# Paired operand copies behind an earlier bound spill in eight attention batches, and a reciprocal root moved to VectorE

## The chip, the cores and the metric

The kernel runs on one core of a Trainium2 chip (trn2). The time is the device time of one execution in microseconds (us); the time of a kernel is the median of its executions. The engines are named as in the profile: PE is TensorE (PEld its weight loads), DVE is VectorE, ACT is ScalarE, POOL is GpSimd, SP is SyncE, which here only issues DMA transfers. An engine takes its instructions in order.

## The reference

An image input (8 batches, 64 channels, 128 time steps, 64 columns) is cut into patches, transformed and projected to 64 features; a text input of 77 tokens per batch is embedded by a small tree. Both together give `h`, 8 batches of 1101 rows of 64. Two layers follow, each on the layer norm of `h`:

```python
h = jnp.concatenate([h, _L0_txt_ref(x_txt, ...)], axis=1)
h = h + _L0_attn_ref(_layernorm(h, axis=-1), ...)
h = h + _L0_ffn_ref(_layernorm(h, axis=-1), ...)
```

The first layer (`_L0_attn_ref`) is a long convolution over the rows, a gated product and a layer norm. The second (`_L0_ffn_ref`) is the attention of this study, with 4 heads of 16 features and 4 query sets ("expansions", e) per head:

```python
q = jnp.einsum('bnsd,neod->bneso', sx, wq)
k = jnp.einsum('bnsd,nod->bnso', sx, wk)
scores = jnp.einsum('bnesd,bntd->bnest', q, k) * d ** 0.5 + causal
att = jax.nn.softmax(scores, axis=-1)
```

Behind it come a gate over the expansions, a residual, a layer norm, two small layers and a last gate.

## The kernel before, in words

Stages follow one another on one core. `stage_front` computes the embeddings; at its start SP loads all weights (L275 to L316) and later waits for them by a count of landed loads (`weights`, 16 for each load). `stage_ssm` normalises the rows, runs the convolution on PE (L695) and the rest of the first layer. `stage_ffn_bounded` is the attention, batch after batch. A fourth stage, `stage_ffn_exact`, is for inputs on which the bound used in the third fails; it does not run here.

**The layer norm ahead of the convolution.** `norm_rows` (L600 to L611, called at L792) works on VectorE: sums, mean, squares, variance (L609, with `1/D` and epsilon). Then it signals POOL, which raises the variance to the power -0.5 (L744, tile `stat`, 128 partitions x 72), and waits for that; L611 multiplies the rows by the root into `ut`, from which the convolution is fed.

**A batch of the attention.** The loop is pipelined by hand: `run(p, att, pro, prev)` issues, in 88 steps, the scores and sums of batch p, the preparation ("prologue") of batch p+1 and the end of batch p-1. The 88 steps are four heads of 22 units. Tables in the code (PRO, EPI, ATT, RES and single numbers such as BOUND = 78 and XNORM = 29) say at which step each side job of PE and each piece of work of VectorE and POOL stands. Side jobs use two banks of `psm`; PE waits for a bank that VectorE has emptied, VectorE for one that PE has filled.

The prologue of batch c = p+1, in its order: SP loads the rows of the batch into `hb` (L1600, after the batch before it has been normalised, semaphore `xn_ok`). At step 29 VectorE waits for that load and normalises (L2066 to L2072, `hb` to `xn`, POOL's root in between). From step 38 on PE turns and projects the rows. VectorE splits q and k into three bf16 parts each, `qs` (128 partitions) and `ks` (64 partitions), the last part at step 76. At step 78 VectorE makes the bound `mt` from norms of q and k, one row for each head and expansion.

Then SP, around one batch boundary, in its queue's order (L1611 to L1642):

1. it spills `ks` and `qs` to a DRAM tensor `qk_parts_b` with 3 parts x 320 rows x 1152 columns per batch, in three transfers (L1611, L1615), and waits until they have landed (semaphore `spilled`, L1617);
2. for each head n it copies q and k parts back into operand tiles `qop[:, n]` and `kop[:, n]`: six products of parts (TERMS_Q, TERMS_K) make 96 rows of a contraction, and each product takes 16 partitions. One transfer for q (L1625: 16 partitions, 4 expansions of 1152 columns, 9216 bytes for each partition) and one for k (L1626: 2304 bytes for each partition), so twelve per head. The copies into head n's tiles wait until the batch before has used them (`scored`);
3. with head 0 it now waits for the bound (`bound_ok`, L1629), spills `mt` to `bound_part` (L1630), waits for the landing (L1631, L1632), and with every head copies one row of it into the 97th row of `qop` (L1633, 9 KB into one partition);
4. for each head it copies the padding mask (L1642, four transfers of 36,864 bytes).

After the four heads SP stores the result of an earlier batch (L1647, L1648), and then begins the next `run`: `hb` for the batch after next (L1600), and `hr`, the same rows for the residual (L1605).

PE begins a head when its 13 transfers have landed (`placed[n]`, L1703), and computes scores (L1688, L1690) as products of `kop` and `qop` over 97 rows; ACT takes the exponentials (L1806), POOL masks the diagonal (L1844), PE sums (L1714).

Of the kernel before, what the change touches and what calls it, by code (L numbers as in the profile page):

```python
# [8 lines left out]
I32 = mybir.dt.int32  # L9
ACT = mybir.ActivationFunctionType  # L10
ALU = mybir.AluOpType
AX = mybir.AxisListType
RMAX = bass.bass_isa.ReduceOp.max

P = 128
B, C, T, V = 8, 64, 128, 64
D = 64
# [13 lines left out]
def bcast(ap, n):  # L31

    return bass.AP(ap.tensor, ap.offset, [*[list(x) for x in ap.ap], [0, n]])
# [8 lines left out]
def rows(ap, n):  # L42

    return bass.AP(ap.tensor, ap.offset, [[0, n], *[list(x) for x in ap.ap]])

# [69 lines left out]
def stage_front(nc, t, w, h1d, krev_d):  # L115
# [5 lines left out]
    with ExitStack() as ctx:  # L121
# [105 lines left out]
        with nc.Block() as block:  # L227
            @block.sync
            def _(sp):
# [49 lines left out]
                for n in range(NH):  # L279
                    r = slice(HD * n, HD * n + HD)  # L280
                    o = HD * n
                    sp.dma_start(w.wbd[r, D * n:D * n + D], t["L0_ffn_wq"][n].rearrange("e o d -> d (e o)"), allow_slow_non_contiguous=True).then_inc(weights, 16)
                    sp.dma_start(w.wbd[r, 256 + o:272 + o], t["L0_ffn_wk"][n].rearrange("o d -> d o"), allow_slow_non_contiguous=True).then_inc(weights, 16)
                    sp.dma_start(w.wbd[r, 320 + o:336 + o], t["L0_ffn_wv"][n].rearrange("o d -> d o"), allow_slow_non_contiguous=True).then_inc(weights, 16)
# [5 lines left out]
                sp.dma_start(w.blkq[:], t["c_blkq"]).then_inc(weights, 16)  # L290
# [29 lines left out]
                sp.wait_ge(weights, 16 * 82)  # L320
# [293 lines left out]
def stage_ssm(nc, t, w, h1d, krev_d, h2d):  # L614
# [4 lines left out]
    with ExitStack() as ctx:  # L619
# [21 lines left out]
        s_h, dve, pv, pr = sem("h_loaded"), sem("u_steps"), sem("u_var"), sem("u_rstd")  # L641
# [11 lines left out]
        with nc.Block() as block:  # L653
# [85 lines left out]
            @block.gpsimd  # L739
            def _(pool):  # L740
                pool.memset(mh[:], -0.5).then_inc(mh_ok, 1)
                pool.wait_ge(mh_ok, 1)
                pool.wait_ge(pv, 1)
                pool.tensor_tensor(stat[:, 3], stat[:, 2], mh[:], ALU.pow).then_inc(pr, 1)  # L744
                with pool.Fori(0, D // (2 * HC)) as it:
                    pool.wait_ge(lv, it + 1)
                    pool.sem_inc(side, 1)
                    pool.tensor_tensor(stl[:, 3], stl[:, 2], mh[:, 0:NA], ALU.pow).then_inc(lr, 1)

                def root(q):  # L750
                    c = slice(GQ * q, GQ * q + GQ)
                    pool.wait_ge(fv, q + 1)
                    pool.tensor_tensor(stat[:, 3, c], stat[:, 2, c], mh[:, c], ALU.pow).then_inc(fr, 1)

                def finish(q):
                    pool.wait_ge(scaled, q + 1)
                    pool.tensor_tensor(cut(z, q), cut(sq, q), cut(hl, q), ALU.add).then_inc(h_ok, 1)

                root(0)
                root(1)  # L760
                finish(0)
                root(2)
                finish(1)
                root(3)
                finish(2)

            @block.vector
            def _(v):
# [10 lines left out]
                for n in range(NH):  # L779
# [12 lines left out]
                norm_rows(nc, v, ch, pv, pr, 1, ut[:, :, 2:2 + NA, :].rearrange("p d a b -> p a b d"),  # L792
                          hh[:], sq[:], stat, NG, cut=B)
                ch.wait()
# [58 lines left out]
TERMS_Q = (0, 1, 0, 2, 0, 1)  # L853
TERMS_K = (0, 0, 1, 0, 2, 1)
# [581 lines left out]
def stage_ffn_bounded(nc, w, h2d, out, flag_d):  # L1436
# [13 lines left out]
    mt_d = nc.dram_tensor("bound_part", (B, HE, LP), BF16).ap()  # L1450
    xsrc = lambda b: h2d[b].rearrange("(a p) d -> p a d", p=P)
    with ExitStack() as ctx:
# [53 lines left out]
                 "sums_copied", "logits", "logits_exped", "gate_logits", "gate_exped", "result", "stored", "spilled", "passed",  # L1506
# [3 lines left out]
         summed, acc_free, logit, logit_exp, glogit, gate_exp, result, stored, spilled, passed, pool_passed, sp_passed,  # L1510
# [75 lines left out]
        with nc.Block() as block:  # L1586
            @block.sync
            def _(sp):
# [5 lines left out]
                def run(p, att, pro, prev):  # L1594
# [11 lines left out]
                    if pro:  # L1606
# [9 lines left out]
                        sp.wait_ge(spilled, c * 64 + 64)  # L1616
                        sp.sem_inc(sp_passed, 1)  # L1617
                        for n in range(NH):
# [4 lines left out]
                            for i, (qp, kp) in enumerate(zip(TERMS_Q, TERMS_K)):  # L1623
                                r = slice(HD * i, HD * i + HD)
                                sp.dma_start(qop[r, n], qk[qp, D * n:D * n + D].rearrange("(e o) q -> o e q", o=HD)).then_inc(placed[n], 16)  # L1625
                                sp.dma_start(kop[r, n], qk[kp, 2 * P + HD * n:2 * P + HD * n + HD]).then_inc(placed[n], 16)  # L1626
                            if n == 0:
                                sp.wait_ge(bound_ok, c + 1)
                                sp.sem_inc(sp_passed, 1)  # L1629
                                sp.dma_start(mt_, mt[:]).then_inc(spilled, 16)  # L1630
                                sp.wait_ge(spilled, c * 64 + 80)  # L1631
                                sp.sem_inc(sp_passed, 1)  # L1632
# [23 lines left out]
            def _(pe):  # L1656
# [21 lines left out]
                def scores(p, u):  # L1678

                    n, un = divmod(u, NU)  # L1680
                    if un == 0:
                        pe.wait_ge(placed[n], (p + 1) * (13 * 16))
# [196 lines left out]
            def _(v):  # L1879
# [24 lines left out]
                def empty(p, base, kind, c):  # L1904
# [33 lines left out]
                    elif kind == "feat":  # L1938
# [4 lines left out]
                        if i == 0:  # L1943

                            v.wait_ge(spilled, (p + 1) * 64 + 16)
# [205 lines left out]
def consts():  # L2151
# [13 lines left out]
    for e in range(NE):  # L2165
# [3 lines left out]
        "c_blkq": (heads[:, None, None] + 8 * np.arange(2)[None, :, None]) == np.arange(16),  # L2169
        "c_blkk": (np.arange(D) // 16)[:, None] == np.arange(16) // 4,  # L2170
# [36 lines left out]
```

## Time and profile before

| what | value |
| --- | --- |
| median of 3 executions | 2014.41 us (1975.29 to 2016.61) |
| the profiled execution | 2002.79 us |
| its span in the profile | 2001.0 us |
| granted TensorE clock, mean over the span | 0.785 |
| PE busy | 1461.0 us (73%) |
| PEld busy | 719.0 us (36%) |
| DVE busy | 887.8 us (44%) |
| ACT busy | 727.6 us (36%) |
| POOL busy | 564.5 us (28%) |
| moved by DMA | 142.69 MB, mean 71 GB/s |

How to read it: the span runs from the first to the last instruction of one execution, and the execution's own time is that span and what lies around it. An engine's share is over all stages; what counts is how a stage waits. The granted clock has two levels in the rows, 1.00 (2.4 GHz) and 0.50 (1.2 GHz). Issuing a DMA is shown for a queue (SPq for SP's), with the time that the issue takes, not the transfer. "idle before <-X" gives the time that an engine stood before an instruction and what released it. In a view of windows the DMA share is the mean busy share of the core's 16 DMA engines; it can read slightly over 1 in a short window.

### The profile page before, as it was taken

The numbers are of one execution on the slowest core, as the hardware profiler recorded it, in microseconds if no ns is written. First come the engines' busy times: TensorE is split into PE (matmuls) and PEld (weight loads), VectorE is DVE, ScalarE is ACT, GpSimd is POOL, SyncE is SP. The second block draws the span as 40 slices with busy tenths as digits, with TensorE's granted clock in tenths as the row PEclk, the third lists the DMA queues.
The fourth block names the chain that finished last, engine by engine and source line by source line (L and its number), as shares of the span: only waits on it lengthen the run. The fifth ranks groups of instructions, "written<-read, shape, count | busy, mean of one in ns | idle before, by whom it ended". The sixth has DMA issues, their size and how long they took to land.

```text
span 2001.0 us, 33558 instructions
## 1 busy us (share of the span) xinstructions
PE 1461.0 (73%) x11700; PEld 719.0 (36%) x11700; DVE 887.8 (44%) x1698; ACT 727.6 (36%) x841; POOL 564.5 (28%) x756
## 2 busy tenths in 40 slices
PE   5730454207999239988988989989989988998963
PEld 5310331107995104433433433433433433433321
DVE  1000145544225573544555554654554564473343
ACT  0000000000122005656456456556446455456640
POOL 3677100112102503223323223323213223323321
PEclk9855677558995558989879789988778888788985
DMA  6500671094850235044035026044026026017000
GB/s 109 99 16 16 122 166 13 0 236 180 302 179 12 65 67 86 10 85 67 10 79 79 10 64 94 10 87 71 10 64 94 10 60 98 1 55 105 1 13 6
DMA packets 147147, 142.69 MB, mean 71 GB/s; under 512 B 85096, under 2 KB 112272, under 8 KB 146974
## 3 DMA queue, kind: packets, MB, share of 16 engines
q1 hardware_dynamic: 127934, 133.51, 31.7%
q10 hardware_dynamic: 14720, 4.87, 1.2%
q0 software_dynamic: 4352, 2.43, 0.6%
q8 instruction: 89, 1.46, 0.4%
q14 instruction: 52, 0.43, 0.1%
HBM read 110.57 MB, written 25.44 MB: 68 GB/s over the span
## 4 chain that ended last, share of the span: by engine, by line
PE 36%; DVE 12%; DMA 5%; issue 5%; POOL 4%; SPq 2%; ACT 2%; DVEq 0%; POOLq 0%; ACTq 0%
PE b_pso L1714 11%; PE b_pss L1690 11%; PE b_psm L1741 3%; POOL b_stat L1825 3%; DMA qk_parts_b<-b_qs 2%; PE b_psm L1758 2%; DMA bound_part<-b_mt 2%; PE b_psm L1770 2%; ACT b_pb L1806 2%; PE b_psm L1673 1%; PE b_psm L1753 1%; PE b_psm L1750 1%; DVE b_rq L1948 1%; PE b_psm L1775 1%; DVE b_qs L1946 1%
## 5 line engine op out<-in xcount | busy, mean ns | idle before, releaser
L1806 ACT ACTIVATE b_pb<-b_pss 128x1024 f32<-128x1024 f32 (+2 forms) x736 | 668.2, 937 | 587.0 <-PE b_pss L1690 454.2
L1844 POOL TENSOR_SCALAR_AFFINE_SELECT b_pb<-b_pb 128x256 f32<-128x256 f32 (+1 forms) x544 | 234.4, 449 | 846.8 <-ACT b_pb L1806 840.2
L1714 PE MATMUL b_pso<-b_pb,b_vop 128*32 128x77 f32 (+4 forms) x5376 | 413.3, 422 | 28.7 <-POOL b_pb L1844 27.3
L1690 PE MATMUL b_pss<-b_qop,b_kop 97*128 97x512 bf16 (+3 forms) x1536 | 377.2, 365 | 56.1 <-DMA b_qop<-bound_part 34.3
L1690 PEld LDWEIGHTS b_pss<-b_qop,b_kop 97*128 97x128 bf16 x1536 | 128.3, 108 | 287.4 <-issue 129.8
L1714 PEld LDWEIGHTS b_pso<-b_pb,b_vop 128*32 128x32 f32 x5376 | 121.8, 120 | 230.3 <-issue 143.0
L695 PE MATMUL psc<-tz,ub 128*32 128x128 f32 x2304 | 128.8, 278 | 45.6 <-DVE ub L805 45.6
L695 PEld LDWEIGHTS psc<-tz,ub 128*32 128x32 f32 x2304 | 127.7, 110 | 46.5 <-issue 45.7
L2029 DVE TENSOR_TENSOR b_ofm<-b_pso,b_mk 128x512 f32<-128x512 f32 (+1 forms) x96 | 51.8, 540 | 195.1 <-PE b_pso L1714 192.3
L1825 POOL TENSOR_TENSOR b_stat<-b_stat,b_mh 128x18 f32<-128x18 f32 x34 | 109.1, 3228 | 38.8 <-DVE b_stat L2100 27.3
L355 PE MATMUL psy<-stream,g 128*128 128x512 f32 x128 | 78.3, 739 | 56.5 <-issue 44.8
L1741 PEld LDWEIGHTS b_psm<-w_mixer,b_ofm 128*128 128x128 f32 (+1 forms) x576 | 81.5, 216 | 100.3 <-issue 80.9
L1741 PE MATMUL b_psm<-w_mixer,b_ofm 128*128 128x84 f32 (+1 forms) x576 | 98.1, 315 | 23.1 <-DVE b_ofm L2029 23.1
L1911 DVE COPY b_ot<-b_psm 128x336 f32<-128x336 f32 (+1 forms) x96 | 40.2, 418 | 156.0 <-PE b_psm L1741 155.2
L412 ACT COPY y<-psy 64x512 f32<-64x512 f32 x16 | 9.3, 579 | 203.2 <-issue 101.7
L1758 PE MATMUL b_psm<-b_xt,w_all 65*128 65x384 f32 (+1 forms) x144 | 75.4, 617 | 0.6 <-DVE b_rq L1948 0.3
L362 PE MATMUL pst<-fold,y 128*128 128x64 f32 x128 | 18.4, 311 | 66.4 <-issue 42.7
L1688 PE MATMUL b_pss<-b_qop,b_kop 97*128 97x308 bf16 x288 | 66.1, 313 | 0.0
L355 PEld LDWEIGHTS psy<-stream,g 128*128 128x128 f32 x128 | 28.6, 228 | 102.0 <-issue 98.3
L730 ACT COPY yc<-psc 96x512 f32 x16 | 17.0, 1060 | 132.8 <-PE psc L695 132.8
L452 POOL TENSOR_TENSOR st<-st,mhalf 77x32 f32<-77x32 f32 (+2 forms) x3 | 10.0, 3334 | 174.9 <-DVE st L468 174.9
L449 POOL DMA_INDIRECT go<-to_d,opi x56 | 54.4, 971 | 17.1 <-issue 17.1
(320 smaller groups left out, 1586.0 us busy)
## 6 DMA issues: line engine op xcount, KB each, us to landing
tz<-taps SPq DMA_DIRECT2D x64, 576.0 KB, 4.5
b_qop<-qk_parts_b SPq DMA_DIRECT2D x192, 144.0 KB
stream<-in_x SPq DMA_DIRECT2D x16, 1024.0 KB
qk_parts_b<-b_qs SPq DMA_DIRECT2D x16, 864.0 KB, 5.1
b_kop<-qk_parts_b SPq DMA_DIRECT2D x192, 36.0 KB
b_mk<-b_mskf SPq DMA_DIRECT2D x128, 36.0 KB, 4.0
qk_parts_b<-b_ks SPq DMA_DIRECT2D x8, 432.0 KB, 4.1
h<-h ACTq DMA_DIRECT2D x9, 256.0 KB, 4.1
```

The source lines that it names most:

```text
L355: mm = pe.matmul(psy[:, k, j, :], g[:, r], x[:, k, 8 * j:8 * j + 8, r * V:(r + 1) * V], start=(r == 0), stop=(r == KB - 1))
L449: pool.indirect_dma_start(go[:, b, j, :], None, to_d, bass.IndirectOffsetOnAxis(ap=opi[:, b, j:j + 1], axis=0)).then_inc(s_gath, 16)
L695: mm = pe.matmul(psc[32 * i:32 * i + 32, g, c, :], ub[:, g, c, o:o + 32], tz[:, k, LP - P - P * dl:LP - P * dl], start=(dl == 0), stop=(dl ...
L1688: mm = pe.matmul(pss[:, u % 2, b, 0:NE * w], lhs, qop[:, n, :, q0:q0 + w], start=True, stop=True, skip_group_check=True)
L1690: mm = pe.matmul(pss[:, u % 2, b, col:col + w], lhs, qop[:, n, e, q0:q0 + w], start=True, stop=True, skip_group_check=True)
L1714: mm = pe.matmul(pso[VW * ee:VW * (ee + 1), (3 * n + x) % 2, q0 - QT * x:q0 - QT * x + w], vop[0:r, j, n, :], pb[0:r, slot_, b, cc:cc + w] ...
L1741: mm = pe.matmul(bank()[0:wd, (a - c[0]) * MIXW:(a - c[0] + 1) * MIXW], ofm[:, (3 * n + x) % 2, (a - c[0]) * P:(a - c[0]) * P + wd], mixer ...
L1758: mm = pe.matmul(bank()[0:m, 0:FB], wall[:, g * P:g * P + m], xt[:, x * FB:(x + 1) * FB], start=True, stop=True)
L1806: nc.scalar.activation(pb[:, s % PB, 0:nb, 0:w], pss[:, s % 2, 0:nb, 0:w], ACT.Exp, scale=float(HD) ** 0.5).then_inc(exped, 1)
L1825: pool.tensor_tensor(st[:, 3, lo:hi], st[:, 2, lo:hi], mh[:, lo:hi], ALU.pow).then_inc(rstd, 1)
L1844: ins = pool.affine_select(out=v_, in_=v_, compare_op=ALU.is_ge, fill=0.0, base=0, pattern=pat, channel_multiplier=-1)
L2029: tt(ofm[:, (3 * n + x) % 2, 0:w], pso[:, (3 * n + x) % 2, 0:w], mk[:, n, QT * x:QT * x + w], ALU.mult).then_inc(acc_free, 1)
```

## The change

The root of the convolution's input is no longer raised by POOL: twelve VectorE instructions take a first guess from the number's bits and improve it by three Newton steps. In the attention, q's rows are reordered: the query weights are loaded by expansion (sixteen transfers in place of four), so that the 4 rows of one feature lie together and a feature's q is one piece of 9216 bytes. The order of the six products is changed so that two that follow each other always differ by a fixed distance in `qk_parts_b`; one transfer copies two of them into 32 partitions. The bound is spilled, with its own semaphore, as soon as it is ready, ahead of the wait for the spill of q. The constant that gathers norms by head (`c_blkqo`) follows the new order of the rows.

```diff
+def inverse_root(nc, ch, out, x, tmp):
+    v, o, i = nc.vector, out.bitcast(I32), x.bitcast(I32)
+    ch.step(v.tensor_scalar(o, i, 1, None, ALU.logical_shift_right))
+    ch.step(v.tensor_scalar(o, o, -1.0, MAGIC, ALU.mult, ALU.add))
+    for scale in (1.0, -2.0, 16.0):
+        ch.step(v.tensor_tensor(tmp, x, out, ALU.mult))
+        ch.step(v.tensor_tensor(tmp, tmp, out, ALU.mult))
+        if scale != 16.0:
+            ch.step(v.scalar_tensor_tensor(out, tmp, -3.0 * scale * scale, out, ALU.add, ALU.mult))
+    ch.step(v.tensor_scalar(tmp, tmp, -0.5 / 4096.0, 1.5 / 16.0, ALU.mult, ALU.add))
+    ch.step(v.tensor_tensor(out, out, tmp, ALU.mult))
...
-                    sp.dma_start(w.wbd[r, D * n:D * n + D], t["L0_ffn_wq"][n].rearrange("e o d -> d (e o)"), allow_slow_non_contiguous=True).then_inc(weights, 16)
+                    for e in range(NE):
+                        sp.dma_start(w.wbd[r, D * n:D * n + D].rearrange("d (o e) -> d o e", e=NE)[:, :, e], t["L0_ffn_wq"][n, e].rearrange("o d -> d o"), allow_slow_non_contiguous=True).then_inc(weights, 16)
...
-                pool.wait_ge(pv, 1)
-                pool.tensor_tensor(stat[:, 3], stat[:, 2], mh[:], ALU.pow).then_inc(pr, 1)
...
-TERMS_Q = (0, 1, 0, 2, 0, 1)
-TERMS_K = (0, 0, 1, 0, 2, 1)
+TERMS_Q = (0, 1, 0, 0, 1, 2)
+TERMS_K = (0, 1, 1, 2, 0, 0)
...
+    pair_of = lambda x, parts, row, dims: bass.AP(x.tensor, x.offset + (parts[0] * (2 * P + D) + row) * LP, [[(parts[1] - parts[0]) * (2 * P + D) * LP, 2], *dims])
...
-                        sp.wait_ge(spilled, c * 64 + 64)
+                        sp.wait_ge(bound_ok, c + 1)
+                        sp.sem_inc(sp_passed, 1)
+                        sp.dma_start(mt_, mt[:]).then_inc(bound_spilled, 16)
+                        sp.wait_ge(spilled, c * 48 + 64)
...
-                            for i, (qp, kp) in enumerate(zip(TERMS_Q, TERMS_K)):
-                                r = slice(HD * i, HD * i + HD)
-                                sp.dma_start(qop[r, n], qk[qp, D * n:D * n + D].rearrange("(e o) q -> o e q", o=HD)).then_inc(placed[n], 16)
-                                sp.dma_start(kop[r, n], qk[kp, 2 * P + HD * n:2 * P + HD * n + HD]).then_inc(placed[n], 16)
+                            for i in range(0, len(TERMS_Q), 2):
+                                r = slice(HD * i, HD * i + 2 * HD)
+                                sp.dma_start(qop[r, n], pair_of(qk, TERMS_Q[i:i + 2], D * n, [[NE * LP, HD], [1, NE * LP]])).then_inc(placed[n], 16)
+                                sp.dma_start(kop[r, n], pair_of(qk, TERMS_K[i:i + 2], 2 * P + HD * n, [[LP, HD], [1, LP]])).then_inc(placed[n], 16)
                             if n == 0:
-                                sp.wait_ge(bound_ok, c + 1)
-                                sp.sem_inc(sp_passed, 1)
-                                sp.dma_start(mt_, mt[:]).then_inc(spilled, 16)
-                                sp.wait_ge(spilled, c * 64 + 80)
+                                sp.wait_ge(bound_spilled, c * 16 + 16)
...
-                        pe.wait_ge(placed[n], (p + 1) * (13 * 16))
+                        pe.wait_ge(placed[n], (p + 1) * (7 * 16))
```

In the program's order, SP's queue at a batch boundary before the change ends the copies of head 0 like this (`b_qop` and `b_kop` are the operand tiles, `qk_parts_b` the spilled parts, `b_mt` the bound):

```order
L1625 DMA b_qop<-qk_parts_b 16x4x1152
L1626 ISA
L1626 DMA b_kop<-qk_parts_b 16x1152
L1625 DMA b_qop<-qk_parts_b 16x4x1152
L1626 DMA b_kop<-qk_parts_b 16x1152
L1630 ISA [waits b_bound_ready]
L1630 DMA bound_part<-b_mt 16x1152
L1631 REGISTER_ALU
L1633 DMA b_qop<-bound_part 1x4608 [waits b_spilled]
L1635 ISA
```

These are the last two pairs of twelve copies, then the wait for the bound, its spill, and the row copy behind the wait for that spill. After the change the same place of SP's queue reads, from the bound on:

```order
L1643 ISA [waits b_bound_ready]
L1643 DMA bound_part<-b_mt 16x1152
L1644 ISA
L1649 ISA [waits b_spilled]
L1653 DMA b_qop<-qk_parts_b 32x1x4608 [waits b_scored]
L1654 DMA b_kop<-qk_parts_b 32x1x1152
L1653 DMA b_qop<-qk_parts_b 32x1x4608
L1654 ISA
L1654 DMA b_kop<-qk_parts_b 32x1x1152
...
L1658 DMA b_qop<-bound_part 1x4608 [waits b_bound_spilled]
```

The bound's wait and spill stand ahead of the wait for the spill of q; six copies of 32 partitions take the place of twelve of 16, and the row copy waits for the bound's own semaphore. In `stage_ssm`, VectorE's order before the change, from the variance to the product with the root (`stat` holds the statistics of the rows, `ut` the normalised rows):

```order
L608 TENSOR_REDUCE stat<-sq 128x72 [waits u_steps]
L609 TENSOR_SCALAR stat<-stat 128x72 [waits u_steps]
L611 TENSOR_TENSOR ut<-hh,stat 128x72x64 [waits u_rstd]
L798 UNCONDITIONAL_BRANCH [waits mh_ready,hl_loaded,u_steps]
L798 ISA
```

The product waits for POOL's root (`u_rstd`). After the change:

```order
L815 TENSOR_SCALAR stat<-stat 128x72 [waits u_steps]
L55 TENSOR_SCALAR stat<-stat 128x72 [waits u_steps]
L56 TENSOR_SCALAR stat<-stat 128x72 [waits u_steps]
L58 TENSOR_TENSOR stat<-stat 128x72 [waits u_steps]
L59 TENSOR_TENSOR stat<-stat 128x72 [waits u_steps]
L61 SCALAR_TENSOR_TENSOR stat<-stat 128x72 [waits u_steps]
...
L62 TENSOR_SCALAR stat<-stat 128x72 [waits u_steps]
L63 TENSOR_TENSOR stat<-stat 128x72 [waits u_steps]
L817 TENSOR_TENSOR ut<-hh,stat 128x72x64 [waits u_steps]
```

Twelve instructions stand between the variance and the product, each behind the one before it, and no wait for POOL.

## Rows read from the trace of the kernel before

**Rows 1.** The page: its first line, the span.

```profile
span 2001.0 us, 33558 instructions
```

**Rows 2.** Waits of PE: line waited for: us in total, times, longest us.

```profile
PE b_pss L1690 <- DMA b_qop<-bound_part: 34.3, 7, 7.7
```

**Rows 3.** Timeline, SP's queue, one boundary: start us, us, engine, line, op, tiles.

```profile
1020.72 2.09 SPq L1615 DMA_DIRECT2D qk_parts_b<-b_qs  x2
1027.60 0.37 SPq L1625 DMA_DIRECT2D b_qop<-qk_parts_b  x1
...
1033.37 0.38 SPq L1626 DMA_DIRECT2D b_kop<-qk_parts_b  x1
1034.03 0.34 SPq L1630 DMA_DIRECT2D bound_part<-b_mt  x1
1039.89 0.24 SPq L1633 DMA_DIRECT2D b_qop<-bound_part  x1
```

**Rows 4.** Timeline of PE at the same boundary, [idle before <-releaser].

```profile
1036.54 0.30 PE L1688 MATMUL b_pss<-b_qop,b_kop 97*128 97x308 bf16 x1
...
1041.91 1.03 PE L1690 MATMUL b_pss<-b_qop,b_kop 97*128 97x512 bf16 x2 [5.07 <-DMA b_qop<-bound_part]
```

**Rows 5.** Timeline of DVE, same boundary: the bound.

```profile
1024.77 0.75 DVE L2088 TENSOR_SCALAR b_mt<-b_bound 16x1152 bf16<-16x1152 f32 x1
```

**Rows 6.** Windows: stretch, length, busy PE PEld DVE ACT POOL, PEclk, DMA share, GB/s.

```profile
1022.00:1026.40 4.40, 4.33 (x30) 1.30 (x29) 3.53 (x9) 3.27 (x4) 0.00 (x0) 1.00 0.98 369
1030.00:1036.00 6.00, 5.61 (x80) 2.63 (x80) 1.41 (x2) 4.71 (x7) 2.45 (x6) 1.00 1.05 132
889.23:889.62 0.39, 0.00 (x0) 0.00 (x0) 0.00 (x0) 0.00 (x0) 0.00 (x0) 1.00 0.06 24
```

**Rows 7.** Load of hb: SP's timeline, its landing, DVE's timeline.

```profile
1075.84 0.42 SPq L1600 DMA_DIRECT2D b_hb<-h  x1
...
DMA to landing us min/median/max: 2.9/3.3/5.0
...
1084.64 0.73 DVE L2066 TENSOR_REDUCE b_statx<-b_hb 128x9 f32<-128x576 f32 x1
```

**Rows 8.** Timeline of DVE and POOL at the root, DVE in a batch, one window.

```profile
443.12 0.20 DVE L609 TENSOR_SCALAR stat<-stat 128x72 f32<-128x72 f32 x1
443.47 11.89 POOL L744 TENSOR_TENSOR stat<-stat,mh 128x72 f32<-128x72 f32 x1 [30.48 <-DVE stat L609]
455.40 7.89 DVE L611 TENSOR_TENSOR ut<-hh,stat 128x4608 f32<-128x4608 f32 x1 [12.08 <-POOL stat L744]
...
851.07 0.23 DVE L2004 TENSOR_TENSOR b_lg<-b_lg,b_mxh 128x72 f32<-128x72 f32 x1
851.34 0.23 DVE L2005 TENSOR_TENSOR b_lg<-b_lg,b_rec 128x72 f32<-128x72 f32 x1
...
448.00:463.00 15.00, 0.00 (x0) 0.00 (x0) 7.60 (x1) 0.00 (x0) 7.37 (x1) 0.50 0.00 0
```

**Rows 9.** SP: issue of a weight load (timeline), its wait at L318 (waits).

```profile
291.49 0.45 SPq L282 DMA_DIRECT2D w_bd<-in_L_ffn_wq  x1
...
SPq L318 <- DVE kr L575: 13.3, 1, 13.3
```

**Rows 10.** Timeline: first and last of seven boundaries, SP and DVE.

```profile
737.91 0.34 SPq L1625 DMA_DIRECT2D b_qop<-qk_parts_b  x1
797.08 0.75 DVE L2066 TENSOR_REDUCE b_statx<-b_hb 128x9 f32<-128x576 f32 x1
...
1637.78 0.37 SPq L1625 DMA_DIRECT2D b_qop<-qk_parts_b  x1
1697.31 0.74 DVE L2066 TENSOR_REDUCE b_statx<-b_hb 128x9 f32<-128x576 f32 x1
```

**Rows 11.** Clock after a boundary (windows), and two score products ahead (timeline of PE).

```profile
1045.00:1050.00 5.00, 5.00 (x30) 2.01 (x30) 0.48 (x2) 2.96 (x3) 1.94 (x5) 0.50 0.88 138
1018.83 0.60 PE L1690 MATMUL b_pss<-b_qop,b_kop 97*128 97x512 bf16 x2
```

More of the change, by code:

```diff
@@ L44, in rows @@
     return bass.AP(ap.tensor, ap.offset, [[0, n], *[list(x) for x in ap.ap]])
+MAGIC = float(0x5F3759DF)
+def inverse_root(nc, ch, out, x, tmp):
[9 more added lines that the diff above has]
+    ch.step(v.tensor_tensor(out, out, tmp, ALU.mult))
 class Chain:
@@ L289, in _ @@
                 sp.dma_start(w.lnb[:], rows(t["L0_attn_ln_b"], P)).then_inc(weights, 16)
-                sp.dma_start(w.blkq[:], t["c_blkq"]).then_inc(weights, 16)
+                sp.dma_start(w.blkq[:], t["c_blkqo"]).then_inc(weights, 16)
                 sp.dma_start(w.blkk[:], t["c_blkk"]).then_inc(weights, 16)
@@ L319, in _ @@
                 sp.wait_ge(kr_stored, 16)
-                sp.wait_ge(weights, 16 * 82)
+                sp.wait_ge(weights, 16 * 94)
             @block.tensor
@@ L640, in stage_ssm @@
         psw = ps("f_psw", [P, 512])
-        s_h, dve, pv, pr = sem("h_loaded"), sem("u_steps"), sem("u_var"), sem("u_rstd")
+        s_h, dve = sem("h_loaded"), sem("u_steps")
         s_tz = [sem(f"taps{k}_loaded") for k in range(2 * HC)]
@@ L791, in _ @@
                 v.wait_ge(s_h, 16 * B)
-                norm_rows(nc, v, ch, pv, pr, 1, ut[:, :, 2:2 + NA, :].rearrange("p d a b -> p a b d"),
-                          hh[:], sq[:], stat, NG, cut=B)
-                ch.wait()
+                ch.step(red(stat[:, 0], hh[:], AX.X, ALU.add))
+                ch.step(ts(stat[:, 1], stat[:, 0], -1.0 / D, None, ALU.mult))
+                ch.step(tt(hh[:], hh[:], bcast(stat[:, 1], D), ALU.add))
+                ch.step(tt(sq[:], hh[:], hh[:], ALU.mult))
+                ch.step(red(stat[:, 0], sq[:], AX.X, ALU.add))
+                ch.step(ts(stat[:, 2], stat[:, 0], 1.0 / D, EPS, ALU.mult, ALU.add))
+                inverse_root(nc, ch, stat[:, 3], stat[:, 2], stat[:, 1])
+                ch.step(tt(ut[:, :, 2:2 + NA, :].rearrange("p d a b -> p a b d"), hh[:].rearrange("p (a b) d -> p a b d", b=B),
+                           bcast(stat[:, 3].rearrange("p (a b) -> p a b", b=B), D), ALU.mult))
                 v.wait_ge(s_hl, 16 * B)
@@ L1505, in stage_ffn_bounded @@
                  "variance", "rstd", "parts_ready", "mask_ready", "bound_ready", "values_put", "scored", "exped", "masked", "summed",
-                 "sums_copied", "logits", "logits_exped", "gate_logits", "gate_exped", "result", "stored", "spilled", "passed",
+                 "sums_copied", "logits", "logits_exped", "gate_logits", "gate_exped", "result", "stored", "spilled", "bound_spilled", "passed",
                  "pool_passed", "sp_passed", "mh_ready", "xn_ready", "fx_ready",
@@ L1509, in stage_ffn_bounded @@
         (late_ok, rn_ok, r_load, h_load, hr_load, full, free, dve, var, rstd, parts, mask_ok, bound_ok, vput, scored, exped, masked,
-         summed, acc_free, logit, logit_exp, glogit, gate_exp, result, stored, spilled, passed, pool_passed, sp_passed,
+         summed, acc_free, logit, logit_exp, glogit, gate_exp, result, stored, spilled, bound_spilled, passed, pool_passed, sp_passed,
          mh_ok, xn_ok, fx_ok, flag_ready, bad_ready, flag_ok, const_ok) = (sem("b_" + n) for n in names)
@@ L1943, in empty @@
                         if i == 0:
-                            v.wait_ge(spilled, (p + 1) * 64 + 16)
+                            v.wait_ge(spilled, (p + 1) * 48 + 16)
                         ch.step(cp(dst(0), bank()[0:m, 0:FB]))
@@ L2169, in consts @@
         "c_blkq": (heads[:, None, None] + 8 * np.arange(2)[None, :, None]) == np.arange(16),
+        "c_blkqo": (4 * (np.arange(P) // 64) + np.arange(P) % 4)[:, None, None] + 8 * np.arange(2)[None, :, None] == np.arange(16),
         "c_blkk": (np.arange(D) // 16)[:, None] == np.arange(16) // 4,
```

## The prediction

> **What bounds the kernel now.** I read the span and the executions first, then the list of waits, then the timeline of SP's queue and of PE at one batch boundary, then stretches of the DMA engines. The span is 2001.0 us [rows 1], the profiled execution took 2002.79 us, and the median of three executions is 2014.41 (1975.29 to 2016.61). The sums here are made against 2002.79; it lies 0.6% under the median. Some 1260 us of it is the last stage from its first batch boundary on, 150 us from one boundary to the next ((1637.78 - 737.91) / 6) [rows 10]. Within a batch TensorE is nearly always busy; at a boundary it waits for the next batch's operands. The list of waits has PE idle for 34.3 us in seven boundaries, for the row copy of the bound [rows 2].
>
> One boundary, in order [rows 3]: SP issues the spill of q at 1020.72; the first operand copy of head 0 at 1027.60, which I call t0 from here on; the last of twelve at 1033.37; only then the spill of the bound, at 1034.03; and the bound's row at 1039.89, when that spill has landed. PE ran out at 1036.8 and restarts at 1041.91, so t0 + 14.3 [rows 4]. VectorE had the bound ready at 1025.5 [rows 5]: for nine microseconds it waited only for its place in SP's order. The boundary after it has the same shape.
>
> Two more things on that queue matter. First, twelve copies move 1,105,920 bytes per head (6 x 147,456 for q, 6 x 36,864 for k). The DMA engines are full meanwhile (share 1.05) but move 132 GB/s, where the spill of q moves 369 at share 0.98 [rows 6]. A copy lands in 16 partitions, a spill leaves from 128. Secondly, the load of the batch after next (hb) is issued on the same queue, after all four heads' copies: at 1075.84, landed some 3.3 us later, and VectorE reads it at 1084.64 [rows 7]. So it has about 5 us to spare, and VectorE takes its instructions in order.
>
> **The change, part by part.**
>
> *The root.* VectorE's step at 443.12 ends at 443.3, POOL's power takes 11.89 us, and VectorE goes on at 455.40 [rows 8]. In its place come twelve VectorE instructions of 128x72. A step of that size takes 0.20 us there, a product of two such tiles 0.23 with the next one 0.27 later [rows 8]; 12 x 0.27 = 3.2 us. Two of them are integer forms, of which no row has this shape; bounds 0.1 to 0.75 us each, and I take 0.27. The saving is 12.1 - 3.2 = 8.9 us. What could be late next is the loads of the convolution's taps: but the DMA engines are idle from 448 to 463 [rows 8], so the stage begins 9 us sooner. **-9.**
>
> *Twelve more weight loads.* Four loads become sixteen, of 0.45 us to issue each [rows 9]: 12 x 0.45 = 5.4 us on SP. SP later waits 13.3 us for VectorE's taps [rows 9], which hides them. **0**; without that cover it would be +5.
>
> *Bound spilled first.* The wait for the bound now stands ahead of the wait for the spill, and the copies are queued behind it. The bound is ready at 1025.5, the spill lands at 1027.5, so the wait costs nothing. Alone this would take the 5.9 us from 1034.0 to 1039.9 out of the chain, and PE would start at once.
>
> *Six paired copies.* Bytes stay the same: three q copies of 32 x 9216 bytes and three k copies of 32 x 2304. Issue time halves, which is off the path. The price lies in the shape. The source of a pair is described as two parts of sixteen rows: the outermost count, which was 16, is now 2, and each part is one contiguous piece to be shared out. No row of the kernel before shows a transfer with an outermost count of two, so I bound it. With an outermost count of 16 all engines are busy [rows 6]. The row copy of the bound has a count of one: it moves 9 KB in 0.39 us at a share of 0.06, which is one engine of sixteen, at 24 GB/s [rows 6]; the spill's 369 GB/s over 16 engines gives 23.5 for each. So the copies go at 48 GB/s on two engines at the one end, and on sixteen at 132 to 264 GB/s (twice as many partitions) at the other. I take two: a count of two lies next to the row with one, and nothing in the code splits it further.
>
> The Trainium skill speaks against the change here (DMA: Bandwidth & Descriptors, section "Why a DMA increments its semaphore by 16 and not by 1"): a transfer uses the largest number of engines up to 16 that divides the slowest dimension of both sides, and on this kind of queue always the lowest-numbered. By it the pair, with 2 on one side and 32 on the other, gets two engines, the same two for every copy. The one-piece row agrees with it; two is not shown by any row.
>
> Per head on two engines: 1,105,920 / 48,000 = 23.0 us. The row copy shows what is added around the data: issued at 1039.89, PE released at 1041.91 [rows 3, 4], 2.0 us of which 0.4 is data, so 1.6. PE restarts at t0 + 23.0 + 0.4 + 1.6 = t0 + 25.0 in place of t0 + 14.3: **+10.7** at a boundary.
>
> *What is queued behind.* The other transfers of this queue are spread over all engines, so each has a part on the two slow ones, behind four heads of copies. Before, a small transfer already took as long as the copies ahead of it: the bound's spill, 36 KB, was issued at 1034.03 and landed 5.9 us later [rows 3]. The load of hb therefore lands at t0 + 4 x 23.0 + 1.6 (four rows) + 1.6 (16 mask copies, 2304 bytes for each engine) + 1.5 (result store and hb itself, 34 KB for each engine) + 1.6 = t0 + 98. VectorE wants it at t0 + 57.0 in this batch, + 59.2 in the first and + 59.5 in the last of the seven that have such a load [rows 7, 10]; I take 58. PE's later start moves VectorE to t0 + 68.7 only, so VectorE stands for some 30 us, and PE stops within three steps, since its side jobs need VectorE to empty their banks. From hb's arrival on the batch's prologue runs as before to its own spill. A batch thus grows by 98 - 58 = 40 us, the boundary's 10.7 included. Seven batches: **+280**. The last boundary has no such load behind it: **+10.7**.
>
> Sum: 2002.8 - 9 + 280 + 10.7 = 2284.5, say **2285**. Bounds: PE can work some three steps ahead during the stall and give back up to 5 us per batch (-35), and the clock is at its lower level after a pause, which costs up to 3.4 us at a restart (rival 2) and is now paid twice (+24); 22 in place of 24 GB/s gives 8 us more per batch (+56). Its own range is 2200 to 2370.
>
> **Rivals.**
>
> 1. *Two engines, but hb is not held up* (its part on the slow engines is let through between copies). Then only the eight boundaries pay: 2002.8 - 9 + 8 x 10.7 = 2079. For it: the copies of heads 1 to 3 have time, at 23 us each against some 37 us of a batch (150 / 4). Against it: the bound's spill, which came no faster than the copies ahead of it [rows 3].
>
> 2. *The copies are spread over many engines: faster.* The mechanism is the removed wait at the boundary, and it decides from the point where head 0 lands by t0 + 9.2, when PE runs out. At 132 GB/s the copies take 8.4 us, at 264 4.2; the bound's spill lands beside them. The 34.3 us go [rows 2]. PE then does not fall to the lower clock: after the pause of 5 us its granted clock is 0.50 (1.2 of 2.4 GHz) from 1041.9 to about 1050 [rows 11], where a pair of score products takes 1.03 us in place of 0.60 [rows 4, 11]; 8.1 us would be 4.7, so up to 3.4 more per boundary. From 2002.8 - 9 - 34 = 1960 down to 1936, so about 1950. For it: the same bytes in larger pieces. Against it: the outermost count. The same comes out at about 1960 to 1975 if each copy had two engines of its own: 294,912 / 48,000 = 6.1 us each, side by side.
>
> The Trainium skill would support the rate of this rival (SBUF — State Buffer, the section on the DMA port swizzle): 16 partitions are reached through four ports and 32 through eight, so twice the rate. The 132 against 369 GB/s above agree with its first half.
>
> 3. *The change does nothing at the boundaries*, gains and losses cancelling, which leaves the root's 9 us: 1994. That needs copies of about 10 us per head, between the two ends, for which no row speaks.
>
> **How the numbers follow.** Chances: the forecast 0.75, rival 1 0.08, rival 2 0.14, rival 3 0.03. The forecast and rival 1 are slower by over 2% (about what a measurement of this kernel can tell from no change), rival 2 is faster: slower 0.83, same 0.03, faster 0.14. The range reaches down to rival 1, 2060, and up to 2390: some nine tenths of the forecast's cases and rival 1 make 0.8. The likeliest case alone has 2200 to 2370.
>
> **What would show it.** In the changed profile: first PE work of a batch at t0 + 25, with PE idle some 16 us there; a DMA share near 0.13 and some 48 GB/s for about 90 us after each boundary; a wait of VectorE for hb at the sum of its rows (L2066 before) of about 30 us in seven batches; and an interval of about 190 us between boundaries. The step that follows the root (455.40 before) should start near 446.5, with no POOL step ahead of it. I am wrong if the copies show a share near 1 and the boundary's wait is gone (rival 2), or if the wait grows while hb arrives in time (rival 1).

## The result, and the profile after

The changed kernel takes 2248.77 us (median of 10 executions, 2227.36 to 2271.49) against 2009.4 for the kernel before (10 executions beside it): ratio 1.1283, 95% interval 1.122 to 1.1346. It is 12 to 13% slower. The ratios here and below leave out executions over 1.5% above their kernel's fastest, so this one is not the quotient of the two medians (1.119). The prediction said 2285, range 2060 to 2390.

The page of the changed kernel begins with the span, against 2001.0 [rows 1]:

```profile
span 2246.1 us, 33196 instructions
```

PE's and DVE's longest waits in the last stage (line waited for: us in total, times, longest us):

```profile
PE b_psm L1795 <- DVE b_ot L1936: 145.0, 7, 26.4
PE b_pss L1715 <- DMA b_qop<-bound_part: 106.4, 7, 15.7
DVE b_statx L2091 <- DMA b_hb<-h: 171.7, 8, 26.6
```

PE's wait at the boundaries was 34.3 [rows 2]. The two others are one wait: VectorE stands for `hb`, and PE for the bank that VectorE then doesn't empty.

One boundary in SP's queue, to be read beside rows 3 (start us, us, line, tiles); t0, as in the prediction, is the start of head 0's first operand copy, here 904.21:

```profile
896.86 2.68 SPq L1640 DMA_DIRECT2D qk_parts_b<-b_qs  x2
901.90 0.33 SPq L1643 DMA_DIRECT2D bound_part<-b_mt  x1
904.21 0.69 SPq L1653 DMA_DIRECT2D b_qop<-qk_parts_b  x1
...
909.05 1.70 SPq L1658 DMA_DIRECT2D b_qop<-bound_part  x1
...
979.65 0.65 SPq L1625 DMA_DIRECT2D b_hb<-h  x1
```

The same boundary on PE and, at the end, on DVE, beside rows 4 and 7:

```profile
928.50 1.03 PE L1715 MATMUL b_pss<-b_qop,b_kop 97*128 97x512 bf16 x2 [15.41 <-DMA b_qop<-bound_part]
...
999.66 1.54 PE L1795 MATMUL b_psm<-b_fxt,w_fcw 65*64 65x384 f32 x2 [26.41 <-DVE b_ot L1936]
...
995.20 0.75 DVE L2091 TENSOR_REDUCE b_statx<-b_hb 128x9 f32<-128x576 f32 x1 [25.89 <-DMA b_hb<-h]
```

PE restarts at t0 + 24.3 and VectorE gets `hb` at t0 + 91.0. SP issues `hb` at t0 + 75.4 here and at the first boundary. At the other five the stores of an earlier result stand ahead of it, and it comes to be issued 87 us after t0. The third boundary, with t0, the second store, `hb` and VectorE's reading of it:

```profile
1091.28 0.74 SPq L1653 DMA_DIRECT2D b_qop<-qk_parts_b  x1
...
1166.97 10.43 SPq L1673 DMA_DIRECT2D out<-b_res  x1
1178.09 0.42 SPq L1625 DMA_DIRECT2D b_hb<-h  x1
...
1182.72 0.75 DVE L2091 TENSOR_REDUCE b_statx<-b_hb 128x9 f32<-128x576 f32 x1 [23.65 <-DMA b_hb<-h]
```

Between t0 and `hb`, at the boundary shown first, the windows show the DMA engines (length, busy engines, PEclk, DMA share, GB/s; rows 6 before):

```profile
918.00:928.00 10.00, 0.00 (x0) 0.00 (x0) 0.00 (x0) 0.00 (x0) 0.00 (x0) 0.50 0.13 52
938.00:950.00 12.00, 11.55 (x81) 3.41 (x80) 8.53 (x19) 10.55 (x13) 1.27 (x4) 1.00 0.14 55
```

A share of 0.13 is what two engines of sixteen give (0.125), at 26 GB/s each. Where the time came from, by the first and the last first copy (729.61 and 2035.27 here, 737.91 [rows 10] and 1797.27 before):

```profile
729.61 0.76 SPq L1653 DMA_DIRECT2D b_qop<-qk_parts_b  x1
...
2035.27 0.75 SPq L1653 DMA_DIRECT2D b_qop<-qk_parts_b  x1
```

Up to the first boundary 8.3 us less; seven batches 1305.7 in place of 1059.4, so 246.3 more (35.2 each; 186.5 from boundary to boundary); from the last boundary on 210.8 in place of 203.7, 7.1 more. Together 245.1, the difference of the spans.

The root, beside rows 8, on DVE's timeline:

```profile
443.89 0.20 DVE L815 TENSOR_SCALAR stat<-stat 128x72 f32<-128x72 f32 x1
444.12 0.20 DVE L55 TENSOR_SCALAR stat<-stat 128x72 int32<-128x72 int32 x1
...
446.96 0.23 DVE L63 TENSOR_TENSOR stat<-stat 128x72 f32<-128x72 f32 x1
447.22 7.90 DVE L817 TENSOR_TENSOR ut<-hh,stat 128x4608 f32<-128x4608 f32 x1
```

From the variance to the product 3.3 us in place of 12.3.

### The profile page after: what moved, and what is told of

It is laid out like the page before. It is cut to its first block, busy times and chain, and to the rows that moved or that the text cites. A ratio compares the mean times of both kernels' runs of the same rounds, so it can differ in the third digit from the quotient of the medians.

```text
span 2246.1 us, 33196 instructions
## 1 busy us (share of the span) xinstructions
PE 1469.6 (65%) x11700; PEld 716.3 (32%) x11700; DVE 890.9 (40%) x1710; ACT 726.8 (32%) x841; POOL 551.3 (25%) x755
## 4 chain that ended last, share of the span: by engine, by line
PE 28%; SPq 17%; DVE 10%; issue 6%; DMA 6%; POOL 2%; ACT 1%; DVEq 0%; POOLq 0%; ACTq 0%
PE b_pso L1739 9%; PE b_pss L1715 8%; SPq L1654 7%; SPq L1653 4%; SPq L1667 3%; DMA b_qop<-bound_part 3%; PE b_psm L1766 2%; SPq L1673 2%; PE b_psm L1783 2%; DMA b_hb<-h 2%; PE b_psm L1795 2%; ACT b_pb L1831 1%; PE b_psm L1778 1%; DMA qk_parts_b<-b_qs 1%; POOL b_stat L1850 1%
## 5 line engine op out<-in xcount | busy, mean ns | idle before, releaser
L1715 PE MATMUL b_pss<-b_qop,b_kop 97*128 97x512 bf16 (+3 forms) x1536 | 384.4, 369 | 139.5 <-DMA b_qop<-bound_part 106.4
L1795 PE MATMUL b_psm<-b_fxt,w_fcw 65*64 65x384 f32 x48 | 27.2, 657 | 154.5 <-DVE b_ot L1936 145.0
L2091 DVE TENSOR_REDUCE b_statx<-b_hb 128x9 f32<-128x576 f32 x8 | 6.0, 754 | 171.7 <-DMA b_hb<-h 171.7
L1850 POOL TENSOR_TENSOR b_statx<-b_statx,b_mh 128x9 f32<-128x9 f32 x8 | 14.4, 1794 | 224.0 <-DVE b_statx L2008 224.0
```

Source lines behind the costliest of these rows:

```text
L1715: mm = pe.matmul(pss[:, u % 2, b, col:col + w], lhs, qop[:, n, e, q0:q0 + w], start=True, stop=True, skip_group_check=True)
L1795: mm = pe.matmul(bank()[0:D, 0:FB], fcw[:, i, :], (hx1 if i else fxt)[:, c * FB:(c + 1) * FB], start=True, stop=True)
L1850: pool.tensor_tensor(st[:, 3, lo:hi], st[:, 2, lo:hi], mh[:, lo:hi], ALU.pow).then_inc(rstd, 1)
```

## The experiments

The theory: the source of a paired copy has an outermost count of two, so two DMA engines carry it; four heads of such copies stand in SP's queue ahead of `hb`. Rivals: pairs (few large transfers into 32 partitions) are slow as such; or `hb` is late because those engines are loaded, from whichever queue it comes. All kernels are the changed kernel but for what the diffs say, unless said otherwise, and each stands beside its own executions of the kernel before.

**Sixteen rows outermost, the pair kept.** (e1)

```diff
-[[(parts[1] - parts[0]) * (2 * P + D) * LP, 2], *dims]
+[dims[0], [(parts[1] - parts[0]) * (2 * P + D) * LP, 2], *dims[1:]]
```

> The changed kernel with only the order of the pair's source turned: sixteen rows outermost, the two parts inside (the rows of the operand tiles are interleaved alike for q and k). Same six transfers per head, same bytes, same 32 partitions, same place of the bound. Theory (the outermost count of the source sets how many DMA engines share a copy): share near 1 while copies run, 132 to 264 GB/s, PE's wait for the bound's row below 5 us in all, no wait of VectorE for hb, time 1930 to 1975. Rival (pairs into 32 partitions are slow as such, whatever the order of the source): time 2220 to 2280, share near 0.17, PE's wait near 106 us.

Measured: 1975.69 us, ratio 0.9857 (0.9787 to 0.9928). One exchange of two dimensions is worth the whole slowdown and more. The windows just after a first copy at 1012.62, and PE at that boundary:

```profile
1014.00:1017.00 3.00, 2.65 (x30) 0.97 (x30) 0.56 (x1) 2.48 (x4) 1.76 (x5) 1.00 1.00 239
1017.00:1020.00 3.00, 3.00 (x59) 1.68 (x52) 0.69 (x1) 2.09 (x4) 0.50 (x2) 1.00 0.75 165
1020.00:1023.00 3.00, 0.68 (x6) 0.41 (x5) 0.51 (x1) 0.43 (x1) 0.50 (x1) 0.88 0.27 49
...
1024.54 1.03 PE L1715 MATMUL b_pss<-b_qop,b_kop 97*128 97x512 bf16 x2 [3.85 <-issue]
```

Share and rate are as the theory has them, and no wait for `hb` is left but the first batch's. One part of the expectation failed: PE's wait at a boundary is not gone, it is 3 to 4 us at five of the seven, put down to "issue". It is not the copies that PE waits for there. The trace marks each landing on the semaphore of its head, and head 0's last mark is at 1020.41, 7.8 us after the first copy and before PE runs out (1020.69). What PE does until 1024.5 is in its own queue, the branch that ends a pass of its loop over the batches (duration in ns, min/median/max; first and last start in us):

```profile
L1599 PEldq COMPARE_BRANCH  x6: 79/4553/5256, 1019.4 to 1770.4; - x6
```

At this boundary the branch runs from 1019.43 to 1024.26, and PE restarts 0.3 us behind it, as it does at the other four. The sixth pass leaves the loop in 79 ns, and at the two boundaries outside the loop PE doesn't wait. The five waits are 18.5 us in all, and the time is just above the range of 1930 to 1975.

**Twelve single copies, two, four or sixteen rows outermost.** (e2, e7, e3) The pairs are undone; `A` is 2, 4 or 16:

```diff
-for i in range(0, len(TERMS_Q), 2): ...
+one_of = lambda x, part, row, z: bass.AP(x.tensor, x.offset + (part * (2 * P + D) + row) * LP, [[z, A], [A * z, HD // A], [1, z]])
+for i, (qp, kp) in enumerate(zip(TERMS_Q, TERMS_K)):
+    sp.dma_start(qop[r, n], one_of(qk, qp, D * n, NE * LP)).then_inc(placed[n], 16)
+    sp.dma_start(kop[r, n], one_of(qk, kp, 2 * P + HD * n, LP)).then_inc(placed[n], 16)
```

> The changed kernel with the pairs undone (twelve copies of 16 partitions per head), but each copy's source described as two rows outermost and eight inside. Theory (outermost count): as slow as the changed kernel, 2220 to 2290, share near 0.17 after a boundary. Rival (the pairs are what is slow): no pair is left, so 1930 to 1990.

> As the kernel with twelve copies and two rows outermost, but four outermost. Theory (the outermost count sets the number of engines): twice the engines, some 100 GB/s and a share near 0.3 after a boundary, about 11.5 us of data per head; PE restarts 14 to 17 us after the first copy; four heads take 46 us and hb lands before it is wanted at 58, so no wait of VectorE for it: 1995 to 2050. Rival (what counts is whether the rows are in one order, not how many are outermost): as slow as with two, 2240 to 2280.

> The changed kernel with the pairs undone: twelve copies of 16 partitions, sixteen rows outermost, each row one piece. Theory and rival alike: the copies are fast again and the earlier bound spill pays, 1935 to 1980. Beside the kernel with pairs and sixteen outermost it tells what pairing itself gains: nothing if the rate goes by engines (within 1%), some 4 us per boundary (2%) if 32 partitions take twice the rate of 16.

Measured: two outermost 2261.73 us, ratio 1.1254 (1.1182 to 1.1325); four 2012.97, 1.0039 (1.0014 to 1.0064); sixteen 1986.22, 0.9897 (0.9826 to 0.9968). One window of each while copies run, in that order:

```profile
919.00:930.00 11.00, 0.79 (x2) 0.13 (x2) 0.00 (x0) 0.00 (x0) 0.00 (x0) 0.50 0.13 52
```

```profile
1026.00:1034.00 8.00, 5.32 (x77) 2.90 (x75) 1.20 (x2) 3.98 (x7) 2.30 (x6) 0.96 0.26 97
```

```profile
1016.00:1022.00 6.00, 5.42 (x52) 1.92 (x49) 2.08 (x3) 4.69 (x7) 3.09 (x8) 1.00 0.97 145
```

Shares of 0.13, 0.26 and 0.97 are what two, four and sixteen engines give. The marks on head 0's semaphore say the same: per batch 98 in e1, 194 in e3 and in the kernel before, 62 with four outermost, 38 with two, 20 in the changed kernel. They come out as 16 for each copy with sixteen outermost, 5 with four, 3 with two, in a pair or not, and 2 for the bound's row (12 x 5 + 2 = 62, 6 x 3 + 2 = 20): below sixteen one more than the outermost count. Without any pair, two outermost are as slow as the changed kernel: pairing isn't the cause, the outermost count is. With four, `hb` lands in time and only the boundaries pay (PE restarts 15.6 us after the first copy, 1039.21 - 1023.62).

**hb from another queue.** (e4) ScalarE issues the load at the start of each batch, SP no longer does:

```diff
+act.wait_ge(xn_ok, p + 2)
+act.dma_start(hb[:], xsrc(p + 1)).then_inc(h_load, 16)
```

> The changed kernel with its slow pairs, but the load of hb is issued by ScalarE at the start of each batch in place of SP behind the copies. Theory (hb stands in SP's queue behind four heads of slow copies): VectorE's wait for hb, 172 us in all in the changed kernel, goes to under 10; the boundaries still pay some 10 us each; time 2060 to 2110. Rival (the two engines are so loaded that any load spread over all engines waits, from whichever queue): the wait stays above 120 us, time 2200 to 2260.

Measured: 2097.98 us, ratio 1.0443 (1.0375 to 1.0511). VectorE's wait for `hb`, PE's wait at the boundaries, and the time in which `hb` lands:

```profile
DVE b_statx L2089 <- DMA b_hb<-h: 0.3, 1, 0.3
PE b_pss L1710 <- DMA b_qop<-bound_part: 123.1, 7, 19.1
...
DMA to landing us min/median/max: 3.0/19.0/20.2
```

The copies are as slow as in the changed kernel, and the late `hb` is gone with its 150 us (2249 to 2098). Both parts of the theory stand apart now. The rival has a grain of truth: issued beside the copies, the load takes 19 us from issue to landing in place of 3.3 [rows 7]. In the changed kernel it took only 4.4 to 4.6 at five boundaries and 15.5 at two; what came late there was its issue, at t0 + 87 or 75, behind everything else that SP had to issue.

**The two other edits alone, on the kernel before.** (e5: the root; e6: the bound's spill ahead of the wait for the spill of q, twelve copies as they were)

> The kernel before with the root alone changed (twelve VectorE instructions in place of POOL's power). Theory: the product with the root starts some 9 us sooner and all that follows is moved as a whole: 0.4% faster, 1990 to 2003. Rival: a load or another engine is late next and takes it back: no earlier start of the convolution.

> The kernel before with the bound's spill alone moved ahead of the wait for the spill of q (twelve copies as they were). The prediction's step says that this takes the 5.9 us out of the chain and PE starts at once: PE's wait of 34 us goes, 1960 to 1975. Rival, from the kernel with twelve contiguous copies (restart at 13.8 us after the first copy, where it was 14.3): the bound's spill had only waited for the copies ahead of it, and PE now waits for the copies themselves: at most 1 us per boundary, 1998 to 2012, PE's wait at a boundary still 3 to 6 us.

Measured: the root alone 2006.13 us, ratio 1.0013 (0.9959 to 1.0067), no difference; the bound first 1992.73, 0.9906 (0.9856 to 0.9956).

With the root alone the convolution begins 7.3 us sooner (first and last start of its products, before and with the root):

```profile
L695 PE MATMUL psc<-tz,ub x2304: 272/273/422, 464.1 to 592.6; 128*32 128x128 f32 x192
```

```profile
L714 PE MATMUL psc<-tz,ub x2304: 272/273/423, 456.8 to 584.2; 128*32 128x128 f32 x192
```

The last stage then took longer, with the same 8676 PE instructions (windows over that stage, before and with the root):

```profile
673.00:1999.00 1326.00, 1109.72 (x8676) 458.33 (x8676) 671.50 (x1413) 672.95 (x761) 370.24 (x593) 0.83 0.29 52
```

```profile
664.00:2007.00 1343.00, 1125.51 (x8676) 465.10 (x8676) 671.62 (x1413) 672.96 (x761) 369.05 (x593) 0.81 0.28 51
```

The granted clock there was 0.81 in place of 0.83, and PE was busy 15.8 us longer. That is in the kernel before too: over the 37 of its executions that the ratios use the mean granted clock lies between 0.774 and 0.796, and a line through them, 3460 - 1857 x clock in us, leaves a spread of 2.7 us only. Measured against that line, the ten executions with the root alone lie 7.1 us below it. So the gain is in its place, and the time doesn't show it, with a clock that was lower by 0.005 in the mean. Such a comparison takes the clock as given: if an edit itself moves the clock, it leaves that part of its effect out, and no run here separates the two.

With the bound first PE still waits, now mostly for "issue" (18.8 in one wait before, that of the first batch, which is the 17.2 here):

```profile
PE b_pss L1690 <- issue: 43.3, 6, 17.2
PE b_pss L1690 <- DMA b_qop<-bound_part: 4.1, 2, 2.2
```

From the issue of q's spill to PE's restart it takes 20.9 us at a boundary (1021.41 to 1042.30) where it took 21.2 before (1020.72 to 1041.91 [rows 3, 4]). But head 0's last landing mark is at 1039.12, 11.0 us after the first copy (1028.11), where it came 14.1 after it before (1041.66). So the bound first does bring the operands in 3 us sooner, and PE can't use it: it stands in its loop's branch, from 1036.26 to 1042.02 here, and in the kernel before from 1035.58 to 1041.63, where the operands landed just as it ended. The branch with the bound first, and before:

```profile
L1574 PEldq COMPARE_BRANCH  x6: 79/5726/7142, 1036.3 to 1816.5; - x6
```

```profile
L1574 PEldq COMPARE_BRANCH  x6: 79/5860/7135, 1035.6 to 1805.1; - x6
```

At the two boundaries outside the loop PE waits for the copies, some 2 us each (the 4.1). The waits at the seven come to 30.2 us in place of 34.3, and by the line above the ten executions gain 4.2. The rival is right on the size of the wait and of the boundary, but has the copies as the cause, which holds at two of the seven only. The time lies between the two ranges, with a clock that was higher (0.787 in the mean, 0.784 for the kernel before).

**The spill of q in two parts.** (e8) On top of e1: each of the two transfers has its own semaphore, and heads 0 and 1 wait for the first only.

```diff
-then_inc(spilled, 16)
+then_inc((spilled, spilled_late)[g], 16)
...
+if n == NH // 2:
+    sp.wait_ge(spilled_late, c * 16 + 32)
```

> The kernel with pairs and sixteen rows outermost, with the two transfers of q's spill on semaphores of their own: the copies of heads 0 and 1 wait for the first only, those of heads 2 and 3 for the second too. Theory (the time from the spill of q to PE's restart is a chain of two landings, one behind the other): copies start up to 2.5 us sooner, PE's 3 to 4 us at a boundary shrink to 1 to 2, 8 to 20 us less than that kernel: 1950 to 1968. Rival (the DMA engines are full with the second half of the spill, so the copies land no sooner): no change, 1970 to 1980.

Measured: 1987.41 us, ratio 0.9901 (0.9868 to 0.9934), not below e1. Issue of the spill, first copy, and PE's restart:

```profile
994.36 2.36 SPq L1640 DMA_DIRECT2D qk_parts_b<-b_qs  x2
...
1000.13 0.65 SPq L1656 DMA_DIRECT2D b_qop<-qk_parts_b  x1
...
1014.36 1.03 PE L1718 MATMUL b_pss<-b_qop,b_kop 97*128 97x512 bf16 x2 [3.90 <-issue]
```

The copies start 5.8 us after the spill's issue in place of 8.0 (1004.58 to 1012.62 in e1), and head 0's last landing mark comes 13.6 us after it (1007.95) in place of 15.8 (1020.41). So an earlier start does bring the copies in earlier. PE restarts 20.0 us after the spill's issue in both all the same: its branch ends at 1014.09 here and at 1024.26 in e1, and the operands had landed before PE ran out in either. Theory and rival both took the copies for what PE waits for. At the same clock the two kernels lie equally far below the line, 23 us.

**Sixteen outermost again, and with POOL's root.** (e9, e10)

> The kernel with pairs and sixteen rows outermost once more, beside its twin with POOL's root, to fix its time and the root's share of it. Theory: 1.0 to 1.6% faster than the kernel before, 1970 to 1985; at the same granted clock some 23 us below it, of which 8 to 9 are the root's.

> The same kernel with the root back on POOL. Theory (the root saves its 9 us in its place, and the granted clock of the last stage, which varies by more than that between executions, hides it in the time): at the same clock 8 to 9 us above its twin, with a difference of the medians between 0 and 20 us. Rival (something later takes the 9 us back): at the same clock no difference.

Measured: e9 1979.31 us, ratio 0.986 (0.9813 to 0.9907); e10 1974.95, 0.9827 (0.9769 to 0.9884). By the medians the root is worth nothing here either; at the same clock e9 lies 21.2 us below the line and e10 16.8, so 4.4 us for the root, half of what was expected, with a spread of 2.7 us from one execution to the next. In both pairs the kernel with POOL's root had the higher clock (0.784 against 0.779, 0.791 against 0.786). Whether the pause of 12 us has to do with that, or it is chance in six to ten executions, stays open. Both kernels, e1 and e10, take 1 to 2% less than the one before and over 10% less than the changed one.

## Why the prediction was right, and where it was not

- *The outermost count.* "I take two" was the choice that decided, and it holds: 0.13 of the engines, by one exchange of dimensions up to 1.00 (e1), in steps of two, four, sixteen (e2, e7, e3). The rule of the Trainium skill (DMA: Bandwidth & Descriptors, "Why a DMA increments its semaphore by 16 and not by 1") is borne out by these shares, and by the landing marks, for 2, 4 and 16; that the engines are the lowest-numbered, no row shows.
- *What is queued behind.* Right in kind, and e4 shows it apart from the boundary. The term of +280 was 246 for seven batches. It was mis-sized by the rate: 24 GB/s for each engine, from one 9 KB row [rows 6], where the copies ran at 26 (52 / 2). Four heads at 52 GB/s take 85 us in place of 92, and VectorE read `hb` at t0 + 91.0 where 98 was worked out (90.3 to 91.9 at the seven). The path was another in part: the sum has `hb` issued on time and waiting in the queue, while SP itself came to issue it late, at t0 + 87 in five batches and 75 in two, in place of 41 to 49 before. Reading `hb` at t0 + 91 alone would make 33 us per batch (91 - 58); 35.2 were measured, and the restart at the lower clock, which the bounds held, is the nearest cause for the rest, though it was not measured apart.
- *The boundary.* PE's restart at t0 + 24.3 (25.0 predicted), its idle time 15.4 (some 16). The last boundary cost 7.1 in place of 10.7. With `hb` in time, e4 stands at 2098, near the 2079 of rival 1.
- *The bounds.* Of the likeliest case they add up to 2250 (2284.5 - 35) and 2365 (2284.5 + 24 + 56); the prediction writes 2200 and gives no reason for the 50 us below. The profiled execution, 2247.89, lies at the lower sum.
- *The root.* In its place 9.0 us, as worked out (8.9). In the time of the whole kernel it can't be seen.
- *Twelve more weight loads at nothing.* The variance came 0.8 us later than before (443.89 against 443.12), but at 444.33 in e5, which doesn't have these loads, so no cost of theirs can be seen.
- *Bound spilled first: this step failed.* It said that alone it "would take the 5.9 us from 1034.0 to 1039.9 out of the chain, and PE would start at once". It took 0.3 out of that boundary and 4.1 of the 34.3 us of waits (e6). Two things were missing. The bound's spill had been late because the copies ahead of it were, and the copies themselves land at t0 + 11.0, 1.6 us after PE runs out. And PE's own branch at the end of a pass, 5.4 to 7.1 us in the kernel before, has no term in the prediction; at five of seven boundaries it ends only 0.03 to 1.7 us ahead of the bound's row. The 34.3 us of rival 2 were wrong for the second reason: in e1 the copies land before PE runs out, and the branch keeps 3 to 4 us at the five. The prediction even named the spill's 5.9 us as time spent behind the copies, in the paragraph on `hb`, and did not draw the conclusion for PE.
- *The rate into 32 partitions.* e1 moved 239 GB/s at share 1.00, e3 145 at 0.97: 1.6 times. The Trainium skill (SBUF — State Buffer, the section on the DMA port swizzle) would make it twice; the measurement has it lower, in windows with several copies at once. The 132 against 369 GB/s that the prediction has agree with its first half agree in kind only: 2.8 times, where sixteen ports against four would make 4. Head 0 landed 7.8 us after the first copy in e1 and 10.8 in e3 (1025.63 - 1014.79). Most of that PE doesn't see, behind its branch: the restart is 20.0 us after the spill's issue against 20.8 in e3 (1028.58 - 1007.83). The medians differ by 10.5 us, 0.5%, with intervals that overlap.

What stays open: why PE's branch takes 3.9 to 4.4 us in the changed kernel and 5.7 to 7.1 in e6. While it lasts, the trace's instruction queue begins two pieces of 16 KB (at 1019.74 and 1020.69 in e1), so that fetching the loop's first instructions is the likely reason; no run changed it. Nor did any run take the branch away, so what the boundaries would gain without it isn't measured.

## What to carry to other kernels

Before a transfer is described with more dimensions, look at the outermost count of its source: the DMA share in a window while it runs tells how many engines carry it. Here the larger dimension outermost cost nothing. A slow transfer is paid twice, once by who waits for it and once by whatever stands behind it in the same queue; ask for the next load on that queue, not only for the consumer. And when the releaser of a wait is a small transfer that lands late, ask what it stood behind and what else ends at the same time, the engine's own branch too: moving it ahead uncovers that. A wait put down to "issue" is not yet a wait for data; the landings tell.

## What was not expected of the hardware

- *A slow queue holds up the engine that issues.* With two engines at work, the issue of a copy, 0.6 us at the start of a boundary, took up to 6.4, and the second store behind the copies 10.4. SP's queue, on the changed kernel's timeline of the first boundary:

```profile
731.13 0.60 SPq L1653 DMA_DIRECT2D b_qop<-qk_parts_b  x1
...
742.45 4.70 SPq L1653 DMA_DIRECT2D b_qop<-qk_parts_b  x1
...
772.36 5.59 SPq L1654 DMA_DIRECT2D b_kop<-qk_parts_b  x1
```

  In the chain that ended last, SP's queue has 17% of the changed kernel's span. So `hb` was issued at t0 + 75 to 87, not at t0 + 48 as before [rows 3, 7]; the prediction had counted only the wait in the queue, and its sum came out 7 us longer (98 against 91).
- *The branch that closes a loop holds PE's queue for 4 to 7 us.* That is at the five passes that go on (3.9 to 7.1 us in the kernels above); the pass that leaves took 0.08. The same branch on ScalarE and POOL took 0.04 (L1599 and L1574). In the kernel before it ends 0.03 to 1.7 us ahead of the late bound's landing, in the changed kernel long ahead of the copies', so neither shows it as a wait of its own.
- *A row dimension in two parts nearly doubles an issue.* Where nothing held them up, the single copies took 0.32 to 0.37 us to issue in e3 and 0.64 in e7, with the same bytes. It is not the number of dimensions alone: before, q's copy of 16x4x1152 took 0.33 to 0.37 as well [rows 3].
- *The clock as the floor of what can be seen.* The 37 executions of the kernel before differ by 42 us (1980.77 to 2022.85) along the granted clock, so a gain of 9 us needs the comparison at the same clock.
